# A graph network on one core: five units of the first layer round gathered during the clears, the table stored from ScalarE's queue, softmax laps of six with a tail of four

## The edit

The softmax round has 32 laps of six and a tail of four fetched units instead of 28 laps of seven; its one-hot tiles are dealt 10, 10, 10, 10, 9, 0 over a lap, and the fronts and backs of the units around a dense one are in another order. In the first layer round GpSimd issues the gathers of five units ahead of the wait for the clears, two of them ahead of the seam reduction, and scatters afterwards; the row gathers of the start use 20 slots instead of 24. The table's stores go from SyncE's queue to ScalarE's. Edge weights, attributes, indices, near rows and keep bits of the first round are loaded ahead of most clears, and edge weights and attributes of the later layer rounds at the end of the round before.

```diff
-LAP = 7
+LAP = 6
 LAPS = 2
 TURN = LAPS * LAP
-TURNS = -(-E // (2 * UE * TURN))
+TURNS = 16
+LATE_TAIL = 4
...
-UNITS = TURN * TURNS
+UNITS = TURN * TURNS + LATE_TAIL
...
+EARLY_UNITS = 2
-ROW_SLOTS = 24
+ROW_SLOTS = 20
-LATE = (10, 10, 10, 10, 9, 0, 0)
+LATE = (10, 10, 10, 10, 9, 0)
...
 def back_to(j):
-    if dense(j):
-        return LAP
-    return 3 if j % LAP >= 3 else 4
+    return LAP if dense(j) or j % LAP == 2 else 3
...
         def message_bank(j):
-            return psD if dense(j) else psM[slot(j) % 3]
+            return psD if dense(j) else psM[j % LAP % 3]
...
@ SyncE, start
             table_weights(0)
+            load_edge_weights(0)
+            load_layer_idx(0, 0)
+            load_layer_idx(1, 1)
+            for j in range(HEAD):
+                load_attr(j, j, j, 0)
...
             sp.wait_ge(keep_padded, 32)
+            load_layer_near(0)
+            load_head_keep()
+            load_layer_keep(0, 0)
...
             for q in range(EARLY_CLEARS, CLEARS):
                 clear(q)
...
@ SyncE, round_edges(l)
-                for c in (0, 2 * ED):
-                    sp.dma_start(wc[c:c + ED, 0:D], ...)
-                    sp.dma_start(wc[c + ED:c + 2 * ED, D:2 * D], ...)
...
-                for g, (c0, n) in enumerate(GROUPS):
-                    sp.wait_ge(ab_ready, l * NG + g + 1)
-                    sp.dma_start(table_v[:, c0:c0 + n, :], ab[:, c0:c0 + n, D:2 * D]).then_inc(table_stored, 16)
...
-                for j in range(HEAD):
-                    load_attr(j, l * UNITS + j, j, 0)
                 for n in range(1, HEAD + 1):
                     sp.wait_ge(away_ready, l * HOT_LAPS + n)
                     load_layer_near(n)
+                all_cleared(sp)
                 sp.wait_ge(seam_got, l * 16 + 16)
...
+                if not isinstance(l, int):
+                    sp.sem_inc(sp_turn, 1)
+                    load_edge_weights(l + 1)
+                    for j in range(HEAD):
+                        load_attr(j, l * UNITS + (UNITS + j), j, 0)
                 sp.dma_start(seam_sum[:, :], sums[HALF - 1, :].partition_broadcast(P)).then_inc(seam_loaded, 16)
...
@ GpSimd
+            pool.wait_ge(row_counted, NT)
+            pool.wait_ge(table_stored, 16 * NG)
+            for j in range(EARLY_UNITS):
+                layer_fetch(0, 0, j)
+            pool.wait_ge(seam_parts, 1)
+            pool.partition_all_reduce(seam_all[:, :], seam_part[:, :], P, bass.bass_isa.ReduceOp.add).then_inc(seam_reduced, 1)
+            for j in range(EARLY_UNITS, LAYER_LAP - 1):
+                layer_fetch(0, 0, j)
+            pool.wait_ge(index_ready, 2)
+            all_cleared(pool)
+            scatter(0)
+            for j in range(LAYER_LAP, LAYER_TURN - 1):
+                layer_fetch(0, 0, j)
+            fetch_turns(0, 1)
+            take_sums(0)
+            with pool.Fori(1, LAYERS) as l:
+                scatter(l)
+                pool.wait_ge(table_stored, l * (16 * NG) + 16 * NG)
+                pool.sem_inc(pool_turn, 1)
+                fetch_turns(l, 0)
+                take_sums(l)
...
@ ScalarE
+            def store_table(g):
+                c0, n = GROUPS[g]
+                act.dma_start(table_v[:, c0:c0 + n, :], ab[:, c0:c0 + n, D:2 * D]).then_inc(table_stored, 16)
...
-            def turn(i, first=False, last=False):
+            def turn(i, first=False):
                 for j in range(TURN):
                     middle(i, j)
-                    if not (last and j >= TURN - 2):
+                    if dense(j + 1):
+                        front(*after(i, j))
+                    if not dense(j + 2):
                         front(*after(*after(i, j)))
                     if not (first and j == 0):
                         back(*ahead(i, j))
...
@ VectorE, softmax round, turn
                 for j in range(TURN):
-                    if not (last and j == TURN - 1):
+                    ends = last and j // LAP == LAPS - 1
+                    if dense(j + 1):
+                        back(i, j)
+                        if not ends:
+                            spread(...)
+                        front(*after(i, j))
+                    elif dense(j):
+                        front(*after(i, j))
+                        if not ends:
+                            late_hot(*after(i, j), slice(0, 3))
+                        back(i, j)
+                        if not ends:
+                            late_hot(*after(i, j), slice(3, None))
+                    else:
                         front(*after(i, j))
                         late_hot(*after(i, j))
-                    back(i, j)
-                    if j % LAP == 4 and not (last and j // LAP == LAPS - 1):
-                        spread(...)
+                        back(i, j)
```

More of the change, by code:

```diff
@@ L73 @@
 assert NEAR % 3 == 0 and NEAR // 2 % 2 == 1
-LATE = (10, 10, 10, 10, 9, 0, 0)
+LATE = (10, 10, 10, 10, 9, 0)
 LAYER_PICKS = (8, 8, 8, 8, 8, 9)
-assert UNITS * 2 * UE >= E and LATE[-1] == 0 and sum(LATE) == LAP * LAP == NT
+assert UNITS * 2 * UE >= E and LATE[-1] == 0 and sum(LATE) == NT
 assert sum(LAYER_PICKS) == NT and (LAPS * NT) % OH_SLOTS == 0 and CREDIT > OH_SLOTS and CREDIT > TURN
@@ L433, in build @@
         src_l = src.rearrange("(l p k) -> l p k", p=P, k=FETCHED * 2 * K)
-        keep_next = keep_d[:, 1:1 + HALF].rearrange("h (l e) -> h l e", e=PAD)
+        keep_next = keep_d[:, 1:1 + (ALL_LAPS + 1) * PAD].rearrange("h (l e) -> h l e", e=PAD)
         rows_l = src_rows.rearrange("(l e) -> l e", e=NEAR)
@@ L473, in _, with load_edge_weights, load_attr, load_layer_idx @@
             sp.dma_start(t_col[:, :], t.partition_broadcast(P)).then_inc(mlp_loaded, 16)
+            def load_edge_weights(l):
+                for c in (0, 2 * ED):
+                    sp.dma_start(wc[c:c + ED, 0:D], msg_w[l, 2 * D:2 * D + ED, :]).then_inc(edge_weights_in, 16)
+                    sp.dma_start(wc[c + ED:c + 2 * ED, D:2 * D], msg_w[l, 2 * D:2 * D + ED, :]).then_inc(edge_weights_in, 16)
+            def load_attr(u, w, j, e):
+                x = j % LAYER_LAP
+                sp.wait_ge(b_ready, freed(w, 4 + x % 2))
+                sp.dma_start(At[attr_rows(x), e, :], attr_u[u]).then_inc(attr_ready[e], 16)
+            def load_layer_idx(n, q):
+                sp.dma_start(idx[:, q, 0:(LAYER_LAP - 1) * 2 * K], layer_src_l[n]).then_inc(idx_ready[q], 16)
+            def load_layer_keep(n, q):
+                for h in range(2):
+                    sp.dma_start(keep[D * h:D * h + D, q, 0:LAYER_LAP * UE],
+                                 layer_keep_l[h, n].partition_broadcast(D)).then_inc(keep_loaded[q], 16)
+            def load_head_keep():
+                for h in range(2):
+                    sp.dma_start(keep[D * h:D * h + D, 1, 0:HEAD * UE],
+                                 keep_d[h, 0:HEAD * UE].partition_broadcast(D)).then_inc(keep_loaded[1], 16)
+            def load_layer_near(n):
+                sp.dma_start(near[:, :], layer_rows_l[n].partition_broadcast(P)).then_inc(near_loaded, 16)
             sp.wait_ge(v_step, WEIGHTS_CLEAR)
             table_weights(0)
+            load_edge_weights(0)
[3 more added lines that the diff above has]
+                load_attr(j, j, j, 0)
             zeros = So[:, :, :].rearrange("p r f -> p (r f)")[:, 0:ZW].unsqueeze(1)
@@ L500, in _ @@
                 clear(q)
[L502 to L516, removed]
             def load_idx(n, q):
@@ L532, in round_edges @@
                 sp.wait_ge(tab_mult, l * NG + NG)
-                for c in (0, 2 * ED):
-                    sp.dma_start(wc[c:c + ED, 0:D], msg_w[l, 2 * D:2 * D + ED, :]).then_inc(edge_weights_in, 16)
-                    sp.dma_start(wc[c + ED:c + 2 * ED, D:2 * D], msg_w[l, 2 * D:2 * D + ED, :]).then_inc(edge_weights_in, 16)
                 sp.dma_start(wu[:, :], upd_w[l, :, :]).then_inc(upd_weights_in, 16)
                 sp.dma_start(ub_col[:, :], upd_b[bass.ds(l, 1), :].rearrange("a f -> f a")).then_inc(upd_weights_in, 16)
-                for g, (c0, n) in enumerate(GROUPS):
-                    sp.wait_ge(ab_ready, l * NG + g + 1)
-                    sp.dma_start(table_v[:, c0:c0 + n, :], ab[:, c0:c0 + n, D:2 * D]).then_inc(table_stored, 16)
                 if not isinstance(l, int):
+                    sp.wait_ge(ab_ready, l * NG + NG)
+                    sp.sem_inc(sp_turn, 1)
                     table_weights(l + 1)
[L544 to L548, removed]
                 def load_starts(u, w, j):
@@ L598, in round_edges @@
                     sp.wait_ge(s_stored[r], l * (16 * UNITS) + (16 * UNITS + 32))
-                sp.dma_start(seam_sum[:, :], sums[HALF - 1, :].partition_broadcast(P)).then_inc(seam_loaded, 16)
[L601 to L606, removed]
+                if not isinstance(l, int):
+                    sp.sem_inc(sp_turn, 1)
+                    load_edge_weights(l + 1)
+                    for j in range(HEAD):
```

(108 more changed lines are left out.)

## The computation

```python
h = relu(layernorm(x))
for l in range(3):                      # the layer rounds
    m = relu(concat(h[dst], h[src], edge_attr) @ msg_w[l] + msg_b[l])
    h = relu(concat(h, segment_sum(m, dst)) @ upd_w[l] + upd_b[l])
x = x + h
h = relu(layernorm(x))
msg = relu(h[src]) + 1e-7               # the softmax round
e = exp(msg * t - segment_max(msg * t, dst)[dst])
agg = segment_sum(msg * e / segment_sum(e, dst)[dst], dst)
x = x + relu((agg + h) @ W1 + b1) @ W2 + b2
```

## Baseline

| | before |
|---|---|
| time, median of 3 runs (lowest to highest) | 7389.1 us (7384.2 to 7389.69) |
| profiled execution | 7388.43 us |
| its span | 7386.4 us |
| granted TensorE clock, mean | 0.918 |
| PE, DVE, ACT, POOL busy, share of the span | 86%, 87%, 40%, 73% |
| from 6300 to 7000 us (softmax round): PE, DVE, POOL busy of 700 us | 550.07, 610.86, 534.75 |
| from 100 to 150 us (clears): PE, DVE, POOL busy of 50 us; DMA share | 7.36, 13.64, 9.35; 1.02 |

### Profiler output for the unedited kernel

The page is one execution under the profiler, slowest core; times in us unless marked ns, Lnnn a source line. Parts: engine busy times, 40 slices in busy tenths (PEclk is TensorE's granted clock), DMA queues, the critical chain, the costliest instruction groups (busy, mean ns, idle before and its releaser), DMA issues. The chain is left out here.

```text
span 7386.4 us, 157168 instructions
## 1 busy us (share of the span) xinstructions
PE 6334.9 (86%) x49135; PEld 3554.4 (48%) x49135; DVE 6398.1 (87%) x9424; ACT 2938.5 (40%) x4203; POOL 5423.0 (73%) x5636
## 2 busy tenths in 40 slices
PE   2999999999799999999789999999967777777776
PEld 2555555555455555555445555555534444444444
DVE  5899999999599999999779999999977888888886
ACT  2333333334234333343334333433324554545453
POOL 3777777777677777777677777777767777777774
PEclk9999999999799999999889999999968888888886
DMA  9344444444244444444334444444423444444442
GB/s 360 93 116 117 117 113 117 119 113 114 57 115 120 113 116 119 115 112 119 93 77 117 116 119 115 113 118 116 116 67 114 133 133 133 134 132 134 129 134 85
DMA packets 1183261, 885.54 MB, mean 120 GB/s; under 512 B 803667, under 2 KB 956310, under 8 KB 1182806
## 3 DMA queue, kind: packets, MB, share of 16 engines
q1 hardware_dynamic: 747782, 381.93, 18.8%
q0 software_dynamic: 180848, 191.17, 12.3%
q10 hardware_dynamic: 254304, 308.44, 11.9%
HBM read 506.58 MB, written 374.35 MB: 119 GB/s over the span
## 5 line engine op out<-in xcount | busy, mean ns | idle before, releaser
L700 POOL DMA_INDIRECT G<-table,idx x5232 | 4997.5, 955 | 1617.8 <-issue 1611.1
L1026 PE MATMUL psN<-oh,pieces 128*64 128x512 bf16 x36456 | 4227.1, 389 | 31.2 <-DVE big L1525 15.8
L1337 DVE TENSOR_SCALAR oh<-away 128x1026 bf16<-128x1026 int16 (+1 forms) x5765 | 3234.5, 623 | 124.8 <-PE psN L1026 35.4
L1026 PEld LDWEIGHTS psN<-oh,pieces 128*64 128x64 bf16 x36456 | 2068.9, 112 | 1953.7 <-issue 209.3
L819 ACT ACTIVATE psN<-pre 128x512 f32<-128x512 f32 x588 | 353.8, 602 | 2757.4 <-DVE pre L1378 2665.8
L1384 DVE TENSOR_TENSOR_SCAN sT<-keep,sT,psN 128x512 f32<-128x512 uint8 x588 | 747.4, 1271 | 51.2 <-ACT psN L819 47.4
L1369 DVE TENSOR_TENSOR_SCAN afill<-keep,afill,psV 128x512 f32<-128x512 uint8 x588 | 747.8, 1272 | 21.4 <-PE psV L1049 16.8
L807 ACT ACTIVATE oh<-apart 128x1026 bf16<-128x1026 bf16 x613 | 650.8, 1062 | 279.0 <-PE psB L1026 156.2
L803 ACT ACTIVATE apart<-away,lane_minus 128x1026 bf16<-128x1026 int16 x613 | 696.2, 1136 | 73.2 <-DVE away L1329 69.0
L1057 PE MATMUL psB<-At,wc 32*128 32x512 f32 x984 | 366.7, 684 | 327.7 <-DMA At<-attr 246.2
L1035 PE MATMUL psS<-ident,sT 128*128 128x128 f32 x2364 | 414.5, 301 | 133.8 <-DVE sT L1384 133.8
(11 more groups left out here) (155 smaller groups left out, 4240.3 us busy)
## 6 DMA issues: line engine op xcount, KB each, us to landing
V<-start_rows SPq DMA_DIRECT2D x1176, 128.0 KB
sums<-So ACTq DMA_DIRECT2D x1176, 128.0 KB
numden<-So ACTq DMA_DIRECT2D x392, 256.0 KB
G<-table,idx POOLq DMA_INDIRECT x5232
near<-layer_rows SPq DMA_DIRECT2D x103, 513.0 KB
start_rows<-So SPq DMA_DIRECT2D x32, 1617.0 KB, 13.8
maxima<-big ACTq DMA_DIRECT2D x196, 256.0 KB
keep<-keep_d SPq DMA_DIRECT2D x198, 192.0 KB
```

Source lines behind the costliest of these rows:

```text
L700: pool.indirect_dma_start(out=G[:, g, k, h, :], out_offset=None, in_=table, in_offset=bass.IndirectOffsetOnAxis(ap=idx[:, q, c + 2 * k + h ...
L1026: ins = pe.matmul(bank[D * h:D * h + D, :], pieces[:, a, s, :], oh[:, n, h, 0:UE], start=(bank is psD and a == 0 and s == 0), stop=False, ...
L1337: ts(hot_rows(oh_at(q, a), late), away_rows(q, late), float(a), None, ALU.is_equal).then_inc(oh_ready, 1)
```

## On the chip

The edit cost 1.5% of the run time.

| | before | after |
|---|---|---|
| time, median | 7389.4 us | 7498.3 us |
| lowest to highest | 7384.2 to 7389.9 | 7491.6 to 7503.3 |
| ratio of after to before, 95% interval | | 1.0151 [1.0139, 1.0164] |
| first load of V (run rows) of the first round | 247.9 us | 311.0 us |
| first round ends (first gather of its sums) | 1881.3 us | 1894.1 us |

The change cost 109 us. The first round ends 13 us later, the second and third add nothing, and the softmax round takes 97 us more. (In the slices of the page before, the turns between rounds are the sixes of the POOL row and the twos and threes of the DMA row, not a 5 and a 3.)

A forecast was written before the change was run, and what follows sets the result against it. The prediction took GpSimd's gathers to bound all four rounds. From 7389 us it subtracted 32 (softmax round), 33 (first layer round) and 3 (later layer rounds), giving 7321 us, range 7285 to 7368 us.

The forecast's parts named there:

- GpSimd's gathers set the pace of all four rounds.: All rounds: gathers bound the time; 962 in a layer round and 932 in the softmax round each take 1200 us.
- A lap of six is 51.5 us; VectorE has 49 us of work; little slack is left, and I take 32 us of the 41.: Softmax round: 168 fetched units become 164, so GpSimd loses 41 us of gathers; 32 us counted as gain.
- Forty gathers, 50 us, now run in time that was idle.: First layer round: early gathers fill GpSimd's time before its scatter at 170.1 us; 50 us of gathers moved there.
- TensorE and VectorE must catch up, up to 77 us; I take 33 us.: First layer round: TensorE's attribute waits, 2.4 us a lap, up to 77 us in 32 laps; 33 us gain taken.
- The extra traffic delays the clears and the scatter by perhaps 10 us.: Start of first layer round: extra traffic in a full DMA delays clears and scatter by perhaps 10 us.
- The later layer rounds: 3 us for earlier weights.: Later layer rounds: they stay paced by GpSimd; loading weights earlier gains 3 us.
- The way to a slower kernel: Softmax round: VectorE paces laps at 55 us, first round gains only 17 us; near 7443 us; slower by over 0.2%: 0.07.

## Review

### Why the prediction was wrong

I forecast 7321 us; it took 7498 us.

**"GpSimd's gathers set the pace of all four rounds."** Right of the kernel before: in the softmax round GpSimd waited 2.7 of 1200 us. With laps of seven put back and the rest of the change kept, that round took 1763.8 us, as before (1764.6 us).

**"A lap of six is 51.5 us; VectorE has 49 us of work; little slack is left, and I take 32 us of the 41."** This is the step that failed, and with it 129 us (32 forecast as gain, 97 measured as loss). The work was sized well: VectorE is busy 1033.66 us for 128 units, 8.08 us a unit, 48.5 us a lap. But the lap takes 56.3 us, since VectorE is idle for 7.8 us of it, and the step left it 2.5 us. Before, VectorE was idle for 8.0 us of a lap of seven (1200 - 1044.62 us for 136 units), so its idle time did not shrink with the lap. Its longest waits, before and after, were for ScalarE's exponentials:

```profile
DVE big L1525 <- ACT psS L927: 67.2, 46, 2.9
DVE big L1571 <- ACT psS L964: 90.0, 42, 4.4
```

That is 3.5 us of a lap of seven and 4.2 us of a lap of six. At the dense unit the wait belongs to a serial chain. TensorE's last pick, ScalarE's logits, VectorE's scan and difference, ScalarE's exponentials and VectorE's read of the dense message follow one another, and only then may the next lap's picks begin, 11.0 us after the last.

**The main cause**, then: in a lap of six the chain of handoffs at the dense unit, and no longer GpSimd, sets the pace: the softmax round took 1861.9 us instead of 1764.6. The lap has one unit without one-hot tiles instead of two, and 32 such chains are run instead of 28. Three runs bear on it. With the order of before kept in laps of six the softmax round took 1955.8 us, 191 more than laps of seven; the new order recovers 94 of them. That the lap of six is dear is thus shown; how much of it is the single unit without tiles, the number of chains or the banks' rhythm is not. With a single ScalarE call moved off the dense unit's chain (the copy out of the unit before, put between the two fronts instead of behind them) the kernel took 7433.5 instead of 7498.3 us and the chain's later part, from VectorE's difference to its read of the dense message, 4.4 instead of 6.2 us; this shows the cause of two thirds of the 97 us. With the 49 tiles dealt to four units instead of five, the same work took 7654.2 us, and VectorE waited 179.6 instead of 90.0 of 1200 us for the exponentials: I read it as units without tiles that leave VectorE nothing to do while ScalarE works. Among these kernels with laps of six, the longer TensorE goes without a pick at the dense unit, the longer is the lap: 9.7 us in the mean and a lap of 54.5 us with the one call moved, 11.5 and 56.3 in the changed kernel, 16.7 and 59.5 in the old order, 19.7 and 61.0 with the tiles in four units. Before the change that stretch was 17.3 us of a lap of seven, with two units without tiles in it, and GpSimd still set the pace. Why the last 30 us of the 97 are left after that one call is moved stays open; the lap there is 54.5 us with 48.7 us of work (1071.71 us busy for 132 units).

The Trainium skill's page "Perfetto Trace Analysis", section "Identifying the Most-Contended Engine", holds that occupancy is for VectorE a fair measure of how close it is to the roofline. This trace agrees only in part: VectorE was busy 87% of the span before and 86% after, and the time changed by 109 us through what its gaps waited for. The next section of that page, "Optimization Strategy", asks to find the gaps and their releasers, and the releasers are what named the chain here.

**"Forty gathers, 50 us, now run in time that was idle."** Wrong: the first of them began at 176.9 us, 6.8 us later than the scatter had begun before the change. The table's 13 stores were issued from 65.9 to 155.2 us, beside clears that fill the DMA (share 1.02 to 1.03), and all had landed only at 176.9 us, so the gathers ran after the clears and ahead of the scatter. V's first load came at 311.0 instead of 247.9 us.

**"TensorE and VectorE must catch up, up to 77 us; I take 33 us."** They did catch up, 50 of 63 us, but that only repaid a delay and gained nothing. With the scatter put ahead of the gathers V came at 260.5 us and the first round ended at 1894.1 us, the same as with the early gathers. GpSimd sets this round's end: it took 1711 us for its scatter and gathers in either order (1717 with the seam reduction between them) and waited for hardly anything, so only an earlier start of that work, which did not come, could have gained time.

**"The extra traffic delays the clears and the scatter by perhaps 10 us."** The size was near (183.3 against 170.1 us with the scatter first), the cause was not. ScalarE stood in table stores, and the bounds from which the scatter's indices come were stored at 163 instead of 119 us. With laps of seven and the stores issued behind that round trip the kernel took 7382.7 instead of 7398.5 us; what was left for the traffic was 3.3 us of the scatter's start.

**"The later layer rounds: 3 us for earlier weights."** Nothing clear: from the first round's end to the third's it took 3550.8 us before and 3549.7 us after.

**The way to a slower kernel** that I named, VectorE as the pace of the lap of six at 55 us and 7443 us in all, had the right place and nearly the right price of a lap (56.3 us), but not the mechanism: VectorE had 48.5 us of work, and the rest was handoffs. I gave slower 7 chances in 100. The trace had the warning in it: TensorE's 6.2 us of waits for rows a lap said that it was early there, not that the chain of the other three was shorter than 51.5 us. In the same window before the change TensorE already waited 85.6 us, in 20 waits, for VectorE's last scan of a unit.

### What to carry to other kernels

Before shortening a lap that one engine paces, time the next longest chain as a chain: follow one lap in the timeline from release to release, and count the part that is paid once a lap as fixed. Busy time plus a guess for slack hides it. In a loop of several in-order engines the place of one call behind another's wait can be worth more than the work moved (65 us here for a call moved by one place). A compute engine that also issues stores must not issue them into a full DMA ahead of a round trip that others wait for.

### What the runs showed of the hardware

- A store's issue can hold the issuing engine. On ScalarE the issue of a table store took 0.39 us in the median of the whole run, but 7.8 us in the median of the first round's 13 and up to 16.35 us, and three together held it for 23.5 to 23.7 us, while the DMA share was 1.03; issued behind the bounds' round trip, twelve of them took 48.2 us at a share of 1.01. The Trainium skill's page "DMA: Bandwidth & Descriptors", section "Queues, rings and completion order", says that SyncE's and ScalarE's queues are rings on the same 16 engines; that agrees with table stores on ScalarE's queue whose issues took 7.8 us in the median beside SyncE's clears, and with a table, asked for from 65.9 us on, that was complete only at 176.9 us.
- A small round trip beside the clears cost more than 14 us: the bounds' store and load took 14.5 us of VectorE's waiting when the store was issued at 119 us (DMA share 1.02). Issued at 163 us, behind the table's stores, the store alone had landed only at 176.5 us.
